# Checking the edge order between the layer-norm groups of a prologue, with the destinations loaded earlier

## The edit

The loads of the destinations move from behind the weights to behind the second of five parts of x. One load is added, which lays the first 45056 destinations out a second time, as 88 partitions of four chunks; the chunk check reads that copy. VectorE takes the chunk maxima and minima behind the second layer-norm group, where it waits for the destinations, the unit maxima behind the third and the unit minima behind the fourth. The comparisons that follow stay behind the last group.

```diff
--- before.py
+++ after.py
@@ -43,7 +43,6 @@
 LEFT = NU - NPER * VU
 R1 = (NPER * U + LEFT) // 2
 DC = NPER * GC
-DROWS = OFF // 2
 NTR = -(-N // P)
 BUILDS = (4, 3, 4, 3, 4, 3, 4, 4, 3, 0, 0, 0, 0, 0)
 STEPS = (2, 1, 2, 2, 1, 2, 2, 1, 2, 0, 1, 1, 0, 1)
@@ -190,7 +189,7 @@
         chk = mlp[0:SROWS, 0:4 * SC].rearrange("p (q e) -> p q e", q=4)
         chk_i = chk.bitcast(I32)
         win_i = work[:, T * D + 256:T * D + 256 + CW].bitcast(I32)
-        chk_c = mlp[0:DROWS, 0:4 * SC].rearrange("p (q e) -> p q e", q=4 * SC // P).bitcast(I32)
+        chk_c = work[0:DC // 4, T * D + 2048:T * D + 2560].rearrange("p (q e) -> p q e", q=4).bitcast(I32)
         cb_i = mlp[0:1, 2048:2048 + DC].bitcast(I32)
         cb_f, off_f = (work[0:1, T * D + 640 + k * DC:T * D + 640 + (k + 1) * DC] for k in range(2))
         zeros = acc[:, 0, 0:(NPAD - N) * D // P]
@@ -234,17 +233,12 @@
             @block.sync
             def _(sp):
                 sp.wait_ge(s_zx, 1)
-                for c in range(NCH - 1):
+                def x_part(c):
+
                     sp.dma_start(X[:, c * TC:(c + 1) * TC, :], rows(x, c * TC, TC)).then_inc(s_xin[c], 16)
-                c = (NCH - 1) * TC
-                if c < T - 2:
-                    sp.dma_start(X[:, c:T - 2, :], rows(x, c, T - 2 - c)).then_inc(s_xin[NCH - 1], 16)
-                sp.dma_start(X[0:LAST, T - 2, :], x[(T - 2) * P:N, :]).then_inc(s_xin[NCH - 1], 16)
-
-                sp.wait_ge(s_zw, 1)
-                for to, of in wts:
-                    sp.dma_start(to, of).then_inc(s_wts, 16)
-
+
+                for c in range(2):
+                    x_part(c)
                 full = (SROWS - 1) * 4 * SC
                 sp.dma_start(chk_i[0:SROWS - 1, :, :], dst[0:full].rearrange("(p q e) -> p q e", q=4, e=SC)).then_inc(s_chk_in, 16)
                 left = E - full
@@ -259,6 +253,17 @@
                     sp.dma_start(base0_i[:, 0:NSC - 1], dst[0:(NSC - 2) * SC + 1:SC].unsqueeze(0)).then_inc(s_chk_in, 16)
                     sp.dma_start(cb_i, dst[0:(DC - 1) * P + 1:P].unsqueeze(0)).then_inc(s_chk_in, 16)
                 sp.dma_start(base0_i[:, NSC - 1:NSC], dst[E0:E0 + 1].unsqueeze(0)).then_inc(s_chk_in, 16)
+                sp.dma_start(chk_c, dst[0:DC * P].rearrange("(p q e) -> p q e", q=4, e=P)).then_inc(s_chk_in, 16)
+                for c in range(2, NCH - 1):
+                    x_part(c)
+                c = (NCH - 1) * TC
+                if c < T - 2:
+                    sp.dma_start(X[:, c:T - 2, :], rows(x, c, T - 2 - c)).then_inc(s_xin[NCH - 1], 16)
+                sp.dma_start(X[0:LAST, T - 2, :], x[(T - 2) * P:N, :]).then_inc(s_xin[NCH - 1], 16)
+
+                sp.wait_ge(s_zw, 1)
+                for to, of in wts:
+                    sp.dma_start(to, of).then_inc(s_wts, 16)
 
                 for c in range(NCH):
                     for t0 in (c * TC, c * TC + TC // 2):
@@ -311,6 +316,27 @@
                     count[0] += 1
                     ins.then_inc(s_v0, 1)
                     dve.wait_ge(s_v0, count[0])
+
+                first_c, high_c, low_c = (work[0:DC // 4, T * D + 1600 + 4 * k:T * D + 1604 + 4 * k] for k in range(3))
+
+                def chunks_read():
+
+                    nc.vector.tensor_copy(base_f[0:1, :], base0_i[:, :]).then_inc(s_chk, 1)
+                    nc.vector.tensor_copy(cb_f, cb_i).then_inc(s_v0, 1)
+                    nc.vector.tensor_copy(first_c, chk_c[:, :, 0]).then_inc(s_v0, 1)
+                    nc.vector.tensor_reduce(high_c, chk_c, AX_X, ALU.max).then_inc(s_v0, 1)
+                    nc.vector.tensor_reduce(low_c, chk_c, AX_X, ALU.min).then_inc(s_v0, 1)
+                    count[0] += 4
+
+                def spans_read(part):
+
+                    first, high, low = (small[0:SROWS, 4 * k:4 * k + 4] for k in range(3))
+                    if part == 0:
+                        nc.vector.tensor_copy(first, chk_i[:, :, 0]).then_inc(s_v0, 1)
+                        count[0] += 1
+                    to, op = ((high, ALU.max), (low, ALU.min))[part]
+                    nc.vector.tensor_reduce(to, chk_i, AX_X, op).then_inc(s_v0, 1)
+                    count[0] += 1
 
                 step(nc.vector.memset(X[:, T - 2:T, :], 0.0))
                 dve.sem_inc(s_zx, 1)
@@ -333,17 +359,15 @@
                     ln_stats(t0, TC, step, s_ln)
                     dve.wait_ge(s_sq, c + 1)
                     ln_scale(t0, TC, step, s_nb)
-
-
-                dve.wait_ge(s_chk_in, 16 * 9)
+                    if c == 1:
+                        dve.wait_ge(s_chk_in, 16 * 10)
+                        chunks_read()
+                    if c in (2, 3):
+                        spans_read(c - 2)
+
                 first, high, low, bad = (small[0:SROWS, 4 * k:4 * k + 4] for k in range(4))
 
                 high_u, low_u = small[0:SROWS, 16:18], small[0:SROWS, 18:20]
-                nc.vector.tensor_copy(base_f[0:1, :], base0_i[:, :]).then_inc(s_chk, 1)
-                nc.vector.tensor_copy(first, chk_i[:, :, 0]).then_inc(s_v0, 1)
-                nc.vector.tensor_reduce(high, chk_i, AX_X, ALU.max).then_inc(s_v0, 1)
-                nc.vector.tensor_reduce(low, chk_i, AX_X, ALU.min).then_inc(s_v0, 1)
-                count[0] += 3
                 dve.wait_ge(s_v0, count[0])
                 nc.vector.tensor_tensor(high_u, high[:, 1:4:2], first[:, 0:4:2], ALU.subtract).then_inc(s_v0, 1)
                 nc.vector.tensor_tensor(low_u, first[:, 0:4:2], low[:, 1:4:2], ALU.subtract).then_inc(s_v0, 1)
@@ -364,13 +388,6 @@
                 step(nc.vector.tensor_reduce(small[0:SROWS, 20:21], high_u, AX_X, ALU.add))
                 step(nc.vector.tensor_tensor(small[0:SROWS, 20:21], small[0:SROWS, 20:21], small[0:SROWS, 21:22], ALU.add))
 
-                nq = 4 * SC // P
-                first_c, high_c, low_c = (work[0:DROWS, T * D + 1600 + k * nq:T * D + 1600 + (k + 1) * nq] for k in range(3))
-                nc.vector.tensor_copy(first_c, chk_c[:, :, 0]).then_inc(s_v0, 1)
-                nc.vector.tensor_reduce(high_c, chk_c, AX_X, ALU.max).then_inc(s_v0, 1)
-                nc.vector.tensor_reduce(low_c, chk_c, AX_X, ALU.min).then_inc(s_v0, 1)
-                count[0] += 3
-                step(nc.vector.tensor_copy(cb_f, cb_i))
                 nc.vector.tensor_tensor(high_c, high_c, first_c, ALU.subtract).then_inc(s_v0, 1)
                 nc.vector.tensor_tensor(low_c, first_c, low_c, ALU.subtract).then_inc(s_v0, 1)
                 nc.vector.tensor_copy(gb_i[:, 0:NPER], cb_f[:, 0:DC:GC]).then_inc(s_v0, 1)
@@ -391,7 +408,7 @@
                 nc.vector.tensor_reduce(first_c[:, 0:1], high_c, AX_X, ALU.add).then_inc(s_v0, 1)
                 count[0] += 2
                 step(nc.vector.tensor_tensor(turns[0:1, 0:1], turns[0:1, 0:1], turns[0:1, 1:2], ALU.add))
-                step(nc.vector.tensor_tensor(small[0:DROWS, 20:21], small[0:DROWS, 20:21], first_c[:, 0:1], ALU.add))
+                step(nc.vector.tensor_tensor(small[0:DC // 4, 20:21], small[0:DC // 4, 20:21], first_c[:, 0:1], ALU.add))
                 nc.vector.tensor_tensor(small[0:1, 20:21], small[0:1, 20:21], turns[0:1, 0:1], ALU.add).then_inc(s_chk, 1)
                 dve.wait_ge(s_chk, 2)
                 step(nc.vector.memset(turns[0:1, 0:1], 0.0))
```

## The computation

```python
def reference(x, src, dst, edge_attr_16, edge_attr_4, edge_weight, ...):
    h = jnp.maximum(_layernorm(x, axis=-1), 0.0)
    x = x + _L0_gnn_ref(h, src, dst, edge_weight, W_self, W_neighbor, bias)
    h = jnp.maximum(_layernorm(x, axis=-1), 0.0)
    x = x + _L1_gnn_ref(h, edge_index, edge_attr_4, edge_attr_16, ...)
    return x

def _L0_gnn_ref(x, edge_src, edge_dst, edge_weight, W_self, W_neighbor, bias):
    act_self = x @ W_self
    gathered = (x @ W_neighbor)[edge_src] * edge_weight[:, None]
    act_neighbor = jax.ops.segment_sum(gathered, edge_dst, num_segments=N_NODES)
    return act_self + act_neighbor + bias
```

## Baseline

| what | value |
|---|---|
| median of three runs | 4062.06 us (4059.81 to 4067.56) |
| profiled execution, its time | 4058.82 us |
| its span in the profile | 4056.7 us |
| busy in the span | PE 91%, PEld 70%, DVE 71%, POOL 69%, ACT 52% |
| DMA | 587.92 MB, mean 145 GB/s |
| granted TensorE clock, mean | 0.979 of full speed |

### One profiled run, no edit

How to read it: one execution, slowest core, us unless ns; L and a number is a source line. 1 busy time by engine, 2 the same in 40 slices (tenths; PEclk the granted TensorE clock), 3 DMA queues, 4 the chain that set the end, 5 groups by cost and what they waited for, 6 DMA issues and landing times. The chain is left out here.

```text
span 4056.7 us, 87619 instructions
## 1 busy us (share of the span) xinstructions
PE 3675.2 (91%) x23420; PEld 2848.1 (70%) x23420; DVE 2899.7 (71%) x7504; ACT 2102.0 (52%) x6864; POOL 2809.9 (69%) x2936
## 2 busy tenths in 40 slices
PE   4999999999999999889999999999999999999974
PEld 3878877877877887776666666666666666666654
DVE  7675575576566567367888888888888888888866
ACT  5454354354345345265555555555555555555532
POOL 6777777777777777617777777777777777777702
PEclk9999999999999999999999999999999999999987
DMA  7555555555455555474555555555555455555423
GB/s 224 156 166 151 147 166 150 146 165 155 143 164 157 148 153 162 129 267 130 133 133 132 133 133 134 133 132 133 133 133 132 132 133 132 134 134 132 129 80 115
DMA packets 491309, 587.92 MB, mean 145 GB/s; under 512 B 247997, under 2 KB 345905, under 8 KB 490306
## 3 DMA queue, kind: packets, MB, share of 16 engines
q0 software_dynamic: 139312, 378.46, 34.5%
q1 hardware_dynamic: 314714, 146.43, 12.8%
q10 hardware_dynamic: 37020, 59.89, 4.1%
HBM read 492.38 MB, written 92.12 MB: 144 GB/s over the span
## 5 line engine op out<-in xcount | busy, mean ns | idle before, releaser
L1136 POOL DMA_INDIRECT work<-up_tab,work x1616 | 1540.0, 953 | 496.3 <-issue 454.6
L1419 ACT ACTIVATE work<-work 128x64 f32<-128x64 f32 x4848 | 1201.3, 334 | 835.7 <-DMA work<-up_tab,work 835.7
L598 POOL DMA_INDIRECT acc<-h_tab,rec_sb x1264 | 1196.8, 947 | 476.4 <-issue 414.0
L1447 PE MATMUL ps<-mlp,work 128*128 128x128 f32 x3232 | 763.5, 318 | 147.0 <-DVE work L1492 137.5
L1447 PEld LDWEIGHTS ps<-mlp,work 128*128 128x128 f32 x3232 | 494.4, 192 | 472.4 <-issue 297.4
L1434 PE MATMUL ps<-m_diag,work 128*128 128x512 f32 x1616 | 809.8, 625 | 9.4 <-DMA work<-r_tab 9.4
L783 PEld LDWEIGHTS ps<-work,acc 128*128 128x128 f32 x5056 | 634.2, 192 | 152.2 <-issue 128.0
L783 PE MATMUL ps<-work,acc 128*128 128x128 f32 x5056 | 650.6, 276 | 13.6 <-DVE work L909 13.6
L1450 PE MATMUL ps<-mlp,work 128*128 128x32 f32 x3232 | 630.3, 277 | 0.0
L1449 PE MATMUL ps<-mlp,work 128*128 128x32 f32 x3232 | 498.2, 236 | 0.0
L1450 PEld LDWEIGHTS ps<-mlp,work 128*128 128x128 f32 x3232 | 494.0, 193 | 0.0
(11 more groups left out here) (235 smaller groups left out, 4272.5 us busy)
## 6 DMA issues: line engine op xcount, KB each, us to landing
r_tab<-acc ACTq DMA_DIRECT2D x202, 256.0 KB
work<-r_tab SPq DMA_DIRECT2D x202, 256.0 KB
work<-up_tab,work POOLq DMA_INDIRECT x1616
acc<-h_tab,rec_sb POOLq DMA_INDIRECT x1264
mlp<-in_edge_attr SPq DMA_DIRECT2D x199, 64.0 KB
h_tab<-work SPq DMA_DIRECT2D x10, 640.0 KB, 7.6
work<-x_tab SPq DMA_DIRECT2D x1, 6400.0 KB, 21.2
x_tab<-mlp ACTq DMA_DIRECT2D x48, 128.0 KB
```

Source lines behind the costliest of these rows:

```text
L598: pool.indirect_dma_start(out=rows_1[:, s, q, :], out_offset=None, in_=h_tab, in_offset=bass.IndirectOffsetOnAxis(ap=rec_i[:, i, q:q + 1], ...
L1136: pool.indirect_dma_start(out=rows_g[:, s, q, :], out_offset=None, in_=table, in_offset=bass.IndirectOffsetOnAxis(ap=idx[:, s, q:q + 1], a ...
L1419: last = nc.scalar.activation(x1s[:, j, v, g, :], rows_g[:, s, q, (v + 1) * C:(v + 2) * C], ACT.Copy, scale=sh[:, s, a:a + 1])
L1447: nc.tensor.matmul(bank[:, 0:4 * W], pair[:, 2, :], hot[:, 1:5, :].rearrange("p a w -> p (a w)"), start=(g == 0), stop=False)
```

## On the chip

About level: a run takes 0.24% more time than it did.

The changed kernel takes 4076.72 us (median; 4074.05 to 4079.13), the kernel before, timed beside it, 4067.1 us: ratio 1.0024, 95% interval 1.0017 to 1.0032. It is slower by some 10 us; the forecast was no change, in a range that ends at 4068. (The kernel before itself was 5 us above the 4062.06 that the forecast started from, so the ratio is the fairer measure.) The profiled execution took 4075.1 us in a span of 4072.4 us.

What follows compares the result with a forecast made beforehand. The prediction took VectorE and the table stores, ending almost together, to bound the prologue, and the edge loop to stay unchanged. With 0.7 us off VectorE and up to 1 us either way from the stores: 4061 us, no change, range 4054 to 4068.

Steps and rivals of the forecast that it cites:

- The work put in between the groups: Prologue, VectorE between layer-norm groups: about 2, 2.4 and 2.3 us put in; some 3 us come back from 1.26 us waits.
- VectorE would end near 47: Prologue: VectorE, through at 53.91 before, would end near 47 and no longer set the end.
- 53.91 less 9 to 10, plus 6.7, less 3: VectorE's end in the prologue: 9 to 10 us leave the tail, work goes between groups, some 3 us come back.
- The stores, which start when SyncE is through with its issues: Prologue's table stores: they remain as the end; one more issue and another order shift them up to 1 us either way.
- VectorE alone sets only 0.74 us of the end: Prologue's end: VectorE is through at 53.91, the stored table lands at 53.17, so shortening VectorE gains at most 0.7 us.
- The chances: Whole kernel: 0.08 faster, 0.86 the same, 0.06 slower; faster by over 0.2% needs stores that end 8 us earlier.
- two signs for it: Prologue: destinations late behind the second group, or last stores too late to fill DMA engines; some 5 us later, 4067 us.

## Afterwards

### Why the prediction was wrong

**The main cause.** The prologue ends 7.95 us later (the edge loop starts at 62.35 instead of 54.40), because SyncE's new order puts x and the table stores back, and because VectorE's small copies now fall into GpSimd's memset of 128x12800 and are held until it ends. With the copies put back behind the layer norm, and the new order left, the loop started at 58.63: 4.2 us of the loss remain with the order, and 3.7 us go with the hold. Each alone is worth more than that where nothing hides it: the new order alone, in the kernel before, put the loop back by 7.3 us, and one copy of 1x256 in the memset, in the kernel before, by 6.7 us. In the changed kernel they overlap, since the third part of x lands while VectorE is held (it had landed by 27.2 in the kernels without the hold, and VectorE is held until 32.09).

**The work put in between the groups: some 2 us behind the second, with some 3 us to come back.** This step failed at the copies. The 2 us count them at the 0.35 us and less that they take in the tail; what else runs at the new place wasn't looked at. From the start of the first copy to the third group's statistics 10.95 us pass (22.57 to 33.52), 9.52 us of them in the copy of 1x404. That it is the memset that holds it was shown from three sides: with the memset run before, from 3.67 to 14.44, the same copy in the same place took 0.36 us; a copy of 1x256 put into the kernel before, at 24.98, took 6.97 us and ended at 31.95, the memset at 31.81; and a reduction on 88 partitions, put at 22.71 into the same memset, took 0.68 us. The Trainium skill, page SBUF — State Buffer, section "Who interferes with whom", has this rule: VectorE's copies and casts can run in a mode that takes a pair of memory ports that it shares with GpSimd, whoever comes first keeps the pair for a whole instruction, and a tensor_reduce never contends on this chip. The trace agrees as far as it can show it, 9.52 and 6.97 us for a cast and a copy, 0.68 us for the reduction; the mode and the ports themselves are in no trace.

The rest of this step held. Two reductions of 2.28 us and a small copy of 0.16 us were put in behind the third and fourth groups, and the stretch from the third group's statistics to ScalarE's last outputs grew by 1.7 us only (19.59 to 37.34 before, 33.52 to 52.93 in the change): of 4.7 us some 3 came back. That VectorE would end near 47 is about 1 us less than the prediction's own terms add up to (53.91 less 9 to 10, plus 6.7, less 3).

**The stores, which start when SyncE is through with its issues, one more than before and in another order: up to 1 us either way.** This step failed too. The stores started 4.8 us later (36.59 against 31.81), and the third part of x, whose delay the prediction put at nothing, let its statistics start at 27.19 with only the order changed, at 19.59 before. The prediction counted issues and took their order for free. But in the kernel before the DMA engines were full where the destinations were put in, 339 GB/s at a share of 1.11 from 12 to 20 us, and half idle around the place they came from, as three windows (the last two numbers are the share and the GB/s) show:

```profile
24.00:26.00 2.00, 0.00 (x0) 0.00 (x0) 1.21 (x5) 1.22 (x4) 2.00 (x1) 1.00 0.70 203
26.00:28.00 2.00, 0.00 (x0) 0.00 (x0) 2.00 (x7) 2.00 (x5) 2.00 (x1) 1.00 0.30 76
28.00:30.00 2.00, 0.00 (x0) 0.00 (x0) 1.22 (x7) 2.00 (x5) 2.00 (x1) 1.00 0.43 104
```

So transfers that met idle engines behind the weights stood in front of x in the change. They cost more than their bytes there: the large loads alone, 1.0 MB or 3.0 us at 340 GB/s, put the third group back by 5.9 us, the two loads of single 4-byte numbers by 1.4 us. The Trainium skill, page DMA: Bandwidth & Descriptors, section on why a DMA increments its semaphore by 16, says that such a transfer uses the largest number of engines up to 16 that divides its rows, 10 for 100 partitions. The trace agrees: at most 10 of the 100 packets of 8 KB were in flight at once. With the 100 and 88 rows cut into 96 + 4 and 80 + 8 it was 16 for the longest stretch, and the 5.9 us became 4.3. What makes up the remaining 1.3 us over the bytes wasn't settled.

**VectorE alone sets only 0.74 us of the end; behind it stand the stores.** Right, and it is why the shorter tail buys nothing. In the changed kernel with the memset run early VectorE is through at 52.30, earlier than the 53.91 of before in spite of a late layer norm, and the loop starts at 58.01, when the stores have landed. In the changed kernel itself VectorE ends at 59.76, 12.8 us behind the 47 that was forecast.

**The chances.** The forecast gave slower 0.06 and named two signs for it, destinations that land late and stores that come late, at 5 us. Both were seen: VectorE waited 3.17 us for the destinations, and the last outputs were stored late. The two causes that weighed most, the held copies and x put back, it did not name. The size was 8 us in the prologue, and with an interval of 1.0017 to 1.0032, 7 to 13 us, that is enough for the measured loss. The profiled executions differ by 15.7 us, but behind the start of the loop they took 4002.3 us before and 4010.05 us after, and the kernels of the experiments, with the same loop, 4002.9 to 4009.1 us: that part scatters, and nothing in it was traced to the change.

### What to carry to other kernels

Before work is moved into idle time of its engine, look at what the other engines run there: a VectorE copy of 404 numbers took 9.5 us inside a GpSimd memset of 11.0 us, and 0.36 us outside of it; a reduction inside took its usual 0.68 us. A load that is moved ahead in a queue can delay what is issued behind it, so price it at its place: here 1.0 MB, 3.0 us by its bytes, put the next load back by 5.9 us where the DMA engines were full. And where two paths end within 0.7 us of each other, shortening one can't win more than that, and pays for nothing that lengthens the other.

### What the runs showed of the hardware

In both cases the hold lasted as long as the memset still ran: a copy of 404 numbers on one partition took 9.52 us with 9.29 us of the memset left, one of 256 numbers 6.97 us with 6.83 left. With two loads of 756 single 4-byte numbers, some 3 KB together, put in front of x, the DMA engines moved 53 GB/s in one window of 2 us at a share of 1.35, and the packets of 1 KB in it took 0.40 us each on average instead of 0.05: a full share doesn't mean that much is moved. And the same issue took SyncE longer behind others: in the kernel before, the four loads of x of 1280 KB each took 0.46 us to issue at the least, and 4.35 us the last of them, from 5.6 us on, when the DMA share was 1.05 to 1.08.
